# The whole own batch is read one unit every 3 of the stream, from the 168th to the 210th, instead of every 4 from the 149th to the 205th

### What does this kernel compute?

```python
def _gn(v, G=32, eps=1e-5):
    g = v.reshape(B_, G, C_ // G, H_, W_)
    m = jnp.mean(g, axis=(2, 3, 4), keepdims=True)
    s = jnp.var(g, axis=(2, 3, 4), keepdims=True)
    return ((g - m) / jnp.sqrt(s + eps)).reshape(v.shape)
...
xc = jnp.clip(x, -8.0, 8.0)                       # x is _gn(input)
s = jnp.maximum(jnp.max(jnp.abs(xc)), EPS) / QMAX # one maximum over all 16 batches
x_int = jnp.clip(jnp.round(xc / s), -QMAX, QMAX)
...
s = jnp.maximum(jnp.mean(jnp.abs(w), axis=(1, 2, 3), keepdims=True), EPS)
w_q = jnp.clip(jnp.round(w / s), -1.0, 1.0)
...
x = x + conv1x1(x_int * s, w_q * s)               # layer 0, input (16, 64, 256, 256) f32
```

### What was edited?

The units 2 to 15 of the batch WHOLE follow the stream units 171, 174, ... 210 in place of 153, 157, ... 205; units 0 and 1 follow unit 168 in place of 149. The number of units, their work and the last size of the turn (6) are the same. The closing of that batch's sums, peaks, variance and square root, set from `ended[WHOLE]`, moves with it, 5 stream units later.

```diff
-WHOLE_EVERY = 4
-WHOLE_FROM = 149
+WHOLE_EVERY = 3
+WHOLE_FROM = 168
```

### What did one profiled run look like?

How to read it: one execution, slowest core, us unless ns; L and a number is a source line. 1 busy time by engine, 2 the same in 40 slices (tenths; PEclk the granted TensorE clock), 3 DMA queues, 4 the chain that set the end, 5 groups by cost and what they waited for, 6 DMA issues and landing times.

```text
span 949.6 us, 9883 instructions; the slowest of 8 cores (941.9 to 949.6 us)
## 1 busy us (share of the span) xinstructions
PE 640.8 (67%) x2252; PEld 378.4 (40%) x2255; DVE 762.8 (80%) x503; ACT 719.3 (76%) x1044; POOL 642.1 (68%) x528
## 2 busy tenths in 40 slices
PE   3766767766777676777677776776777777566650
PEld 2444444444444454444444444444444446300000
DVE  2878877787787788787787798988988899799990
ACT  2969777887788788787788787877787788678860
POOL 4877878787787778888777888877788887200000
PEclk9999999999999999999999999999999998655555
DMA  9999999999999999999999999999999999999998
GB/s 276 331 332 335 338 333 337 337 337 336 336 336 338 338 335 333 340 339 339 338 337 339 340 334 340 338 340 335 335 342 338 322 273 318 333 332 333 348 353 285
DMA packets 45144, 315.26 MB, mean 332 GB/s; under 512 B 5152, under 2 KB 5152, under 8 KB 8224
## 3 DMA queue, kind: packets, MB, share of 16 engines
q1 hardware_dynamic: 44928, 314.59, 98.2%
q10 hardware_dynamic: 160, 0.03, 0.0%
HBM read 281.05 MB, written 33.55 MB: 331 GB/s over the span
## 4 chain that ended last, share of the span: by engine, by line
SPq 39%; DMA 32%; DVE 11%; issue 4%; PE 4%; ACT 4%; POOL 2%; DVEq 0%; ACTq 0%; POOLq 0%
SPq L340 39%; DMA slots<-others 31%; DVE slots L624 7%; PE product L670 3%; DVE levels L567 2%; ACT slots L459 2%; POOL slots L396 2%; DMA slots<-halves 1%; DVE levels L615 1%; PE product L706 1%; PE product L662 1%; ACT product L456 1%; ACT product L451 0%; ACT levels L478 0%; DVE stats L588 0%
## 5 line engine op out<-in xcount | busy, mean ns | idle before, releaser
L396 POOL TENSOR_TENSOR slots<-slots 128x512 f32<-128x512 f32 x512 | 640.2, 1273 | 170.6 <-DMA slots<-others 124.2
L670 PE MATMUL product<-slots,levels 128*128 128x256 f32 x1984 | 553.2, 405 | 217.5 <-POOL slots L396 185.2
L567 DVE TENSOR_REDUCE levels<-slots 128x1 f32<-128x2048 f32 x216 | 490.2, 2283 | 140.3 <-ACT slots L459 138.8
L670 PEld LDWEIGHTS product<-slots,levels 128*128 128x128 f32 x1984 | 347.6, 194 | 421.3 <-issue 390.5
L459 ACT ACTIVATE slots<-slots,levels 128x2048 f32<-128x2048 f32 x216 | 432.6, 2003 | 20.5 <-ACT product L456 0.7
L456 ACT ACTIVATE product<-product 128x256 f32<-128x256 f32 x216 | 79.3, 367 | 140.1 <-PE product L670 138.6
L588 DVE TENSOR_REDUCE stats<-slots 128x1 f32<-128x2048 f32 x64 | 145.5, 2276 | 0.0
L478 ACT ACTIVATE levels<-slots,stats 128x1024 int16<-128x1024 f32 (+1 forms) x66 | 79.4, 1213 | 18.5 <-PE product L706 17.2
L706 PE MATMUL product<-levels,w_lhsT 128*128 128x512 bf16 x125 | 63.7, 609 | 38.6 <-DVE levels L615 38.6
L624 DVE SCALAR_TENSOR_TENSOR slots<-product,stats,slots 128x1024 f32<-128x1024 f32 (+1 forms) x66 | 82.3, 1246 | 1.1 <-PE product L706 0.6
L419 ACT ACTIVATE product<-slots,stats 128x2048 f32<-128x2048 f32 x32 | 62.5, 1954 | 0.5 <-ACT product L428 0.2
(11 more groups left out here) (70 smaller groups left out, 37.6 us busy)
## 6 DMA issues: line engine op xcount, KB each, us to landing
slots<-others SPq DMA_DIRECT2D x216, 1024.0 KB, 33.7
slots<-own SPq DMA_DIRECT2D x44, 1024.0 KB, 33.0
out<-slots SPq DMA_DIRECT2D x28, 1024.0 KB, 25.0
slots<-halves SPq DMA_DIRECT2D x16, 512.0 KB, 9.6
out<-slots SPq DMA_DIRECT2D x8, 512.0 KB, 7.4
slots<-weight ACTq DMA_DIRECT2D x2, 16.0 KB, 7.7
```

What stands on the lines that cost most here:

```text
L396: pool.tensor_tensor(folded[i % 2][:, to:to + ADDED], held(item)[:, a:a + ADDED], held(item)[:, b:b + ADDED], ALU.add).then_inc(pair_folde ...
L567: nc.vector.tensor_reduce(peaks[:, n:n + 1], held(item) if n < UNITS else half_squares[n % 2], AX_X, ALU.max).then_inc(reduced, 1)
L670: mm = pe.matmul(to, sums, folded[i % 2][:, at:at + FOLD], start=opens and at == 0, stop=closes and at + FOLD == PAIRS * ADDED)
```

### What were the times without the change?

| | before |
|---|---|
| time, median of 3 runs | 940.16 us (939.58 to 941.97) |
| profiled execution, span of its slowest core | 949.6 us (cores: 941.9 to 949.6 us) |
| busy: DVE, ACT | 762.8 us (80%), 719.3 us (76%) |
| busy: PE, POOL | 640.8 us (67%), 642.1 us (68%) |
| moved by DMA | 315.26 MB, mean 332 GB/s |
| read from and written to HBM | 281.05 MB, 33.55 MB |

### What was expected?

Transfers were taken to bind the kernel where the change acts; cutting the thin stretch's loss from 6.4 to 4.5 us, with DVE just keeping up, gains 1.9 us, giving 938.5 us, range 933.5 to 944 us.

### What happened to the run time?

The kernel needs nearly the same time, 0.20% more.

The changed kernel is slower by 0.2%: 942.52 us median (941.45 to 945.37) against 941.13 us (939.58 to 943.3), ratio 1.0020, 95% interval 1.0013 to 1.0027. Measured once more against the kernel before it gave 942.47 against 940.62 us, ratio 1.0017 (1.0008 to 1.0026). The prediction was 938.5 us. A ratio compares all executions of both kernels and is not the quotient of the two medians, which is 1.0015 in the first comparison and 1.0020 in the second.

The account below looks back on a forecast made before the run.

Parts of the forecast that it names:

- The kernel is bound by its transfers where the change acts: From 600 to 740 us: DMA engines busy 0.99 of the time at 338 GB/s, DVE, the busiest engine, 120 of 140 us.
- If the loss goes with the length of the thin stretch, a gain of 1.9 us: From 740 to 790 us, 295 GB/s loses 6.4 us; shortened from 50 to 35 us it loses 4.5 us.
- DVE still keeps up, barely: Per three stream units and one own unit: 11.9 us of DVE reductions against 12.4 us of transfers.
- What the reading gains should reach the end, as the DMA engines are busy 0.97 of the storing stage: Storing stage: with its DMA engines busy 0.97 of the time, the reading's 1.9 us gain should reach the end.
- The strongest way to a slower kernel: Closing at units 212 to 217 meets halves, DVE behind: half a microsecond per last eight groups, 944 us; slower chance 0.26.

### Why was the prediction wrong?

The change moves one batch's last reads to 5 stream units later, 210 in place of 205, at one own unit per 3 stream units. The prediction was a gain of 1.9 us, 938.5 us; measured were 942.5 us, 0.2% slower than before. **The main cause:** DVE has extra work behind the last own unit, and in the changed kernel there is no time left to work it off. The extra work is that unit's second reduction (2.2 us) and the closing of the batch (2.8 us of small operations on its sums and peaks). At the last stream unit, 215, DVE was 10.0 us behind POOL in place of 7.1, and the time from that unit's arrival at POOL to the first store grew from 41.3 to 44.4 us. The transfers, which bind the kernel again later on, then ran dry around the first store. From the unit's arrival to 35 us behind the first store the DMA engines were idle for 4.8 us in place of 0.9, which is more than the 1.7 us of idle time that the change saved ahead of it. With the last two own units' second reductions cut to 64 columns, 4.1 us of DVE's work gone, DVE was 7.7 us behind, the time to the first store fell to 42.2 us, and the kernel took 940.27 us in place of 942.47 us. With the last own unit moved on to stream unit 214 at the old spacing of 4, the kernel took 944.34 us, ratio 1.0037.

**"The kernel is bound by its transfers where the change acts": held for the stream, not for its end.** While some 33 us of transfers are under way, DVE's 120 of 140 us are hidden. But behind the last stream unit the data are there before DVE is: POOL's waits for the 16 half-size items that end the reading (3.1 us on core 2) were gone in the changed kernel. From DVE's start on the last stream unit to the first store it took 34.0 to 34.7 us in all kernels whose own batch was through by then, whatever the DMA did.

**"If the loss goes with the length of the thin stretch, a gain of 1.9 us": right in kind, too large.** The loss of 6.4 us was read from one core, at 295 GB/s. The same window has 306 to 308 GB/s as the mean of the 8 cores, in two profiles, a loss of 4.5 to 4.6 us, and 314 to 316 GB/s in the changed kernel, 3.6 to 3.9 us. The stream from unit 148 to 215 became 0.8 us shorter, of 256.8. The idle time of the DMA engines from 600 us to unit 215 fell by 1.0 us between the first profiles and by 1.7 us between the second.

**"DVE still keeps up, barely" (11.9 us of reductions against 12.4 us of transfers), so it was put into the sum at nothing: this was the step that failed.** As an average it is true, and has even more room than it said: back to back the reductions start 2.20 us apart, so five take 11.0 us. With the spacing of 3 but the old end at 205 the kernel took 0.9994 of the time before, so the density costs nothing that was measured. What matters is how far DVE is behind at one moment, the last stream unit. The backlog drains slowly: in the kernel before from 9.9 us at unit 209 to 7.1 us at unit 215, under half a microsecond per unit. A peak 5 units later is simply still there. The sum had a term for the stream and none for the time from the last stream unit to the first store, which measured 3.1 us more. The Trainium skill, in "VectorE: DVE Perf Modes", section "The perf-mode tier table", says that `tensor_reduce` has only the 1x mode. This trace agrees with 2283 ns for 2048 columns, 1.1 ns for each.

**"What the reading gains should reach the end, as the DMA engines are busy 0.97 of the storing stage": true for most of that stage, but not for its start.** From 850 to 930 us the DMA share was 1.01 in both kernels. DVE began its last combination 96.2 to 96.3 us after the first store in every kernel, and the end came another 21 to 24 us after it was done, when the queued stores had landed. But the queue has first to fill. In the changed kernel the stores issued up to 840 us landed after some 4 us, those from 860 us on after 22 to 23 us. From 830 to 840 us the DMA share was 0.80 in the changed kernel and 1.03 before (core 2), and in the first 35 us behind the first store the DMA engines were idle for 3.4 us in place of 0.7. So a late first store delays the end, and what the reading had gained was lost here. From unit 148 to the end it took 420.0 us in place of 418.1.

**The strongest way to a slower kernel was named, at 944 us, with a chance of 0.26, and came near to what happened.** It was DVE behind at the denser cadence as fewer slots are left, and the closing of the own batch meeting the half-size items. DVE was behind, but not from the cadence, as the spacing of 3 with the old end shows. The closing isn't enough by itself: with the units left at 205 and only the closing 5 units later the kernel was faster, ratio 0.9986 (0.9978 to 0.9995). Nor was it PE's wait for the closing's sum, which was taken away in the changed kernel and left the time to the first store at 44.5 us. But the closing's 2.8 us come on top of the last reduction. DVE's delay behind POOL rose from 8.5 to 10.3 us while the closing ran, and with the last own unit at 214 the reduction and the closing together account for the 4.8 us by which DVE's way from unit 215 to the first store grew.

**What stays open.** How much of the changed kernel's cost is the closing's and how much the last reductions' isn't shown: no run took the closing away from a late last own unit, and the reductions were cut in the changed kernel only, not in the kernel before. The late end with the old spacing measured 1.0001 (0.9992 to 1.0010), though its time to the first store, 43.8 us, is 2.5 us longer than before and its DMA engines were idle for 7.0 us in place of 4.5. A shorter stream (unit 148 to 215, 254.8 us against 256.7, scaled by the stretch ahead of it) would balance it, but one profile doesn't settle that, and two profiles of one kernel differed in this figure by 1.3 to 1.4 us. An unchanged kernel measured 1.0007 in the same kind of comparison, 1.1 us between the medians, so single differences of a microsecond are not safe; that the change costs rests on two comparisons, 1.0020 and 1.0017, that agree. The 0.14% that the late closing gained wasn't traced to its source.

### What carries over to other kernels?

When extra work is spread over a stream, its average load tells whether the stream keeps up; where its last portion stands tells what is left over at the end. Leave the engine with the least slack enough units after the last extra portion to drain, at the difference between its rate and that of the data, and look for the tail in a sum of its own: from the last unit's arrival to the first thing that needs all of them. If transfers bind the stage behind that as well, look for the idle time of the DMA engines at the hand-over: 4.8 us here in place of 0.9. A gain in the stream is lost when the consumer behind it is already late.

### What did the runs show of the hardware?

The rate of the transfers differed between two profiled executions of the same kernel, for which the record has no cause and doesn't say whether they ran on one chip: 336 and 340 GB/s from 20 to 500 us, with the DMA share at 0.99 and 1.00, and 446.9 and 441.5 us from unit 20 to unit 148. That is 5.4 us, about three times the effect under study. The medians of the kernel before lay at 941.13, 944.99 and 940.62 us in the three sets of times, so each run is compared only with its own set. Two single profiles can't be compared by their spans; lengths inside a stage, scaled by a stretch that both kernels share, can.
